# Values' bias folded into the output bias, the values' copy on ScalarE, and new places for the side work of an attention and graph-attention kernel

## The chip, the cores and the metric

One core of a Trainium2 chip runs the whole kernel. The metric is the device time of one execution in microseconds (us), of which the median of several runs is given.

## The reference

For each of 16 batches of 512 rows by 256 features, with one adjacency `adj` of 512 x 512, two layers follow each other, both with a residual and a layer norm without gain or bias:

```python
q = split_heads(h @ Wq.T + bq); k = split_heads(h @ Wk.T + bk); v = split_heads(h @ Wv.T + bv)   # 8 heads of 32
scores = where(adj == 0, -inf, q @ k.T / sqrt(32))
x = layernorm(x + (softmax(scores) @ v) @ Wo.T + bo)
h = x @ W                                    # 256 -> 128
e = leaky_relu(h @ a[0] + (h @ a[1]).T, 0.2) - 1e9 * (1 - adj)
x = layernorm(x + concat(softmax(e) @ h, h))
```

The rows of a softmax sum to one. So `bv` adds the same vector to every row of the attention's output, and `Wo @ bv` to every row behind the output product.

## The kernel before

The kernel gives each engine its own list of instructions, written by hand, and orders them among the engines by counting semaphores. A batch is one iteration: it is written out for batches 0 and 1, looped for 2 to 14 (`batches`), written out for 15, and a last iteration 16 only finishes batch 15.

**Steps.** An iteration has U = 16 steps u. A step is one head and one half of its 512 query rows, as two tiles s of 128 rows: `place(u)` gives steps 0 to 3 the first half of heads 0 to 3, steps 4 to 7 their second half, 8 to 15 the same for heads 4 to 7. For each step TensorE makes the scores (`scores`, L345 to L353, 96 rows deep: q and k are each split in a high and a low part, and three products are stacked in one), VectorE adds the mask and takes the row's minimum (`mask`, L774), ScalarE takes the exponential and its sum (`exponential`, L601), VectorE the reciprocal (L780), GpSimd scales (`normalize`, L1008), TensorE transposes (`probs_transposed`, eight transposes, L359), and ScalarE and VectorE copy one half each out of PSUM (`pt_copy0` L608, `pt_copy1` L786). The stages run ahead of the step by leads: scores by 4, masks and exponentials by 3, normalisation by 1. There are two PSUM banks for the scores and two for the transposes, so T8 of a step waits until both copies of the step before are made. Every four steps `pv` multiplies with the values (L375), and ScalarE copies the result (`ot_copy`, L627).

**Side work.** Beside the steps runs all else, in three PSUM banks m0, m1 and m2: for the next batch (a) the transposes of x, its high part by ScalarE (`x_hi`, L588) and low part by VectorE (`x_low`, L754), the products for q and k (`qk_tile`, L325 to L327), their high parts with bias by ScalarE (`qk_hi`, L595), low parts by VectorE (`qk_low`, L759), and the products for the values (`v_half`), to which VectorE adds their bias (`v_add`, L766). For this batch (b) the output product (L384), whose sum with `x_bo` (x plus the output bias, GpSimd, L1049) VectorE takes (`residual`, L794). For the batch before (c) the second layer: `edge_parts` (ScalarE, L616, L618), `leaky` (GpSimd, L1037), `edge_mask` (VectorE, L818), `edge_exponential` (ScalarE, L645), transposes (L413) and their copies (L651), product (L419).

**What sets the order.** Four tables, `pe_place` (L463), `act_place` (L676), `dve_place` (L891) and `pool_place` (L1059), give each side work a place (u, n): the step, and the point in it at which `beside(u, n)` is called in that engine's list. On TensorE point 2 is behind the transposes, 3 ahead of the first score tile, 4 between the two. Each engine takes its list in order, so an instruction that waits holds up everything behind it.

**Queues.** SP issues the loads of x, the stores of the output, and the stacking transfers (L254): for each head six transfers between SBUF tensors, three for q and three for k, once the high and low parts of its tile are ready. The scores of steps 12 to 15 are those of the next batch, so they wait for the stacks of its heads 0 to 3.

**Prologue.** The weights are loaded, transposed and split; then come q, k and v of batch 0; VectorE adds the values' bias twice, reduces W1 with a (L878), and makes the first masks; the first scores wait for the first stacks.

Of the kernel before, what the change touches and what calls it, by code (L numbers as in the profile page):

```python
# [25 lines left out]
P = 128  # L26
# [7 lines left out]
def gat_kernel(nc, x, adj, Wq, bq, Wk, bk, Wv, bv, Wo, bo, W1, a1, out):  # L34
# [21 lines left out]
    with ExitStack() as ctx:  # L56
# [17 lines left out]
        bias_v = sb("bias_v", [P, D])  # L74
# [69 lines left out]
        s_v_bias = sem("s_v_bias")  # L144
        s_o_bias = sem("s_o_bias")
# [115 lines left out]
        def _(sp):  # L261
# [15 lines left out]
            sp.dma_start(bias_v[:, :], bv.partition_broadcast(P)).then_inc(s_v_bias, 16)  # L277
# [38 lines left out]
        def _(pe):  # L316
# [146 lines left out]
            pe_place = {  # L463
# [5 lines left out]
            }  # L469

            def iteration(b, has_next, has_main, has_prev, has_late):
# [85 lines left out]
                for u in range(U):  # L557
# [15 lines left out]
                    beside(u, 4)  # L573
# [10 lines left out]
        def _(act):  # L584
# [85 lines left out]
            nc.scalar.copy(wo[:, :, :].rearrange("p c d -> p (c d)"), wo_turned).then_inc(w_hi_done, 1)  # L670
            for g in range(EXP_LEAD):
                for s in range(2):
                    exponential(g, g, s)
# [7 lines left out]
            }  # L681

            def iteration(b, has_next, has_main, has_prev, has_late):
                a, c = b + 1, b - 1

                def beside(*at):
# [10 lines left out]
                    if has_prev and at == act_place["edge0"]:  # L697
                        edge_parts(c, 0)
                    if has_next and at == act_place["q0"]:
                        qk_hi(a, 0, q_hi, 0, bias_q, m0)  # L700
                    if has_prev and at == act_place["edge1"]:
                        edge_parts(c, 1)
# [4 lines left out]
                    if has_prev and at == act_place["edge2"]:  # L707
                        edge_parts(c, 2)
                    if has_next and at == act_place["k1"]:
                        qk_hi(a, 3, k_hi, 1, bias_k, m1)  # L710
                    if has_prev and at == act_place["edge3"]:
                        edge_parts(c, 3)
                    if has_prev and at == act_place["exp0"]:
                        edge_exponential(c, 0)
                    if has_prev and at == act_place["exp1"]:
# [35 lines left out]
        def _(dve):  # L751
# [10 lines left out]

            def v_add(a, half, bank):
                wait(dve, v_done, 2 * a + half + 1)
                wait(dve, v_cur_done, C * a)
                nc.vector.tensor_tensor(v_new[:, 2 * half:2 * half + 2, :],  # L766
                                        bank[:, :].rearrange("p (t d) -> p t d", t=2),
# [365 lines left out]
```

## Time and profile before

| | us |
|---|---|
| median of 3 runs | 873.4 (872.89 to 873.74) |
| the profiled execution | 874.21 |
| its span, first to last instruction | 872.2 |
| mean granted TensorE clock | 0.982 of full speed |

The page of the profile has, per engine, the time with an instruction running. "PE" is TensorE's matmuls, "PEld" its weight loads, which overlap them. Groups of instructions name the line, what is written and what is read. In a timeline a row gives the start and the length of an instruction or of several alike; successive matmuls overlap in it, so that the distance of two starts says more than a length. The idle time in brackets is that ahead of the row, with what ended it.

### The profile page before, as it was taken

The page shows a single profiled execution, that of the slowest core. Times are in us where ns is not written, and L with a number is a line of the kernel's source. Part 1 is how long each engine was busy: PE and PEld are TensorE (multiplying, and loading weights), DVE is VectorE, ACT ScalarE, POOL GpSimd, SP SyncE. Part 2 cuts the span into 40 slices and gives each one's busy share as a digit, 9 for nine tenths or more (in the row PEclk, how much of TensorE's full clock was granted, in tenths as well). Part 3 has the DMA queues.
Part 4 walks back from the last instruction along what each step waited for, and adds up shares of the span by engine and source line. Part 5 has one row for each costly group of instructions (what it writes and reads, how often), then busy time and mean ns, then how long its engine had stood idle before and what let it go on. Part 6 is the DMA issues. An engine that isn't in the chain of part 4 may idle for free.

```text
span 872.2 us, 25394 instructions
## 1 busy us (share of the span) xinstructions
PE 836.3 (96%) x6992; PEld 696.6 (80%) x6992; DVE 758.0 (87%) x2327; ACT 752.2 (86%) x1829; POOL 635.0 (73%) x870
## 2 busy tenths in 40 slices
PE   6998999999999999999999999999999999999873
PEld 5686888888888888888888888888888888888563
DVE  5788799989989998998999899899989989998834
ACT  3876998989899898989989898998989899898933
POOL 2746667787786778778677877867787786778944
PEclk9799999999999999999999999999999999999996
DMA  6413142332314233241323324142332414232000
GB/s 197 118 47 98 40 101 60 99 95 68 100 57 102 57 100 92 66 102 57 100 59 99 93 66 101 56 102 60 99 94 64 102 57 102 60 96 74 25 26 24
DMA packets 56399, 70.15 MB, mean 80 GB/s; under 512 B 13488, under 2 KB 31536, under 8 KB 56368
## 3 DMA queue, kind: packets, MB, share of 16 engines
q1 hardware_dynamic: 55856, 68.73, 29.2%
q0 software_dynamic: 512, 1.05, 0.5%
q8 instruction: 14, 0.23, 0.1%
q14 instruction: 17, 0.14, 0.1%
HBM read 11.01 MB, written 8.39 MB: 22 GB/s over the span
## 4 chain that ended last, share of the span: by engine, by line
PE 89%; ACT 3%; SPq 3%; issue 1%; DMA 1%; DVE 1%; POOL 0%; ACTq 0%; POOLq 0%; DVEq 0%
PE pt_bank L359 24%; PE s_bank L352 14%; PE o_bank L375 13%; PE m L419 7%; PE m L384 6%; PE m L325 5%; PE m L327 5%; PE m L326 5%; PE m L400 3%; PE m L413 3%; SPq L254 3%; PE m L392 2%; PE m L320 2%; ACT probs L601 1%; PE m L407 1%
## 5 line engine op out<-in xcount | busy, mean ns | idle before, releaser
L1008 POOL TENSOR_SCALAR probs<-probs,rden 128x512 f32<-128x512 f32 x512 | 355.2, 706 | 135.3 <-DVE rden L780 133.9
L601 ACT ACTIVATE probs<-probs,row_min 128x512 f32<-128x512 f32 x512 | 381.4, 746 | 10.5 <-DVE row_min L774 10.5
L774 DVE CUSTOM_DVE_ANT_0 probs<-s_bank,mask 128x512 f32<-128x512 f32 x512 | 337.2, 683 | 38.3 <-PE s_bank L352 34.8
L359 PE MATMUL pt_bank<-ident,probs 128*128 128x128 f32 x2048 | 268.8, 274 | 2.4 <-ACT pt L608 2.3
L359 PEld LDWEIGHTS pt_bank<-ident,probs 128*128 128x128 f32 x2048 | 240.7, 141 | 28.9 <-POOL probs L1008 4.0
L352 PE MATMUL s_bank<-k_stack,q_stack 96*128 96x512 f32 x512 | 207.4, 461 | 8.2 <-DMA k_stack<-k_hi 4.2
L608 ACT COPY pt<-pt_bank 128x512 f32<-128x512 f32 x256 | 153.8, 601 | 42.4 <-PE pt_bank L359 42.2
L786 DVE COPY pt<-pt_bank 128x512 f32<-128x512 f32 x256 | 175.5, 686 | 5.8 <-PE pt_bank L359 5.5
L375 PE MATMUL o_bank<-pt,v_cur 128*32 128x256 f32 x2048 | 124.1, 383 | 0.0
L352 PEld LDWEIGHTS s_bank<-k_stack,q_stack 96*128 96x128 f32 x512 | 90.5, 192 | 40.6 <-issue 22.9
L1037 POOL TENSOR_TENSOR edge<-edge,p1t 128x512 f32<-128x512 f32 x64 | 83.3, 1303 | 37.8 <-ACT p1t L618 36.8
L601 ACT ACTIVATION_READ_ACCUMULATOR probs<-probs,row_min 128x1 f32 x512 | 110.4, 216 | 0.0
L375 PEld LDWEIGHTS o_bank<-pt,v_cur 128*32 128x32 f32 x2048 | 60.1, 110 | 44.0 <-issue 10.6
L384 PE MATMUL m<-wo,ot 128*128 128x256 f32 x256 | 65.8, 380 | 0.5 <-ACT ot L627 0.5
L419 PE MATMUL m<-h,p1t 128*128 128x128 f32 x512 | 64.1, 279 | 1.4 <-ACT p1t L651 1.4
L818 DVE CUSTOM_DVE_ANT_0 edge<-edge,mask 128x512 f32<-128x512 f32 x64 | 57.0, 913 | 9.1 <-POOL edge L1037 9.1
L419 PEld LDWEIGHTS m<-h,p1t 128*128 128x128 f32 x512 | 62.3, 196 | 3.3 <-ACT p1t L651 2.0
L1013 POOL TENSOR_TENSOR rstd<-moments,neg_half 128x2 f32<-128x2 f32 x64 | 44.9, 702 | 25.5 <-DVE neg_mean L802 25.5
L325 PE MATMUL m<-xt_hi,qkv_hi 128*128 128x512 f32 x128 | 53.1, 415 | 0.0
L645 ACT ACTIVATE edge<-edge,edge_min 128x512 f32<-128x512 f32 x64 | 50.1, 785 | 0.7 <-DVE edge_min L818 0.7
L327 PE MATMUL m<-xt_hi,qkv_lo 128*128 128x512 f32 x128 | 50.7, 396 | 0.0
L326 PE MATMUL m<-xt_lo,qkv_hi 128*128 128x512 f32 x128 | 50.5, 394 | 0.0
(79 smaller groups left out, 1277.5 us busy)
## 6 DMA issues: line engine op xcount, KB each, us to landing
q_stack<-q_hi SPq DMA_DIRECT2D x256, 64.0 KB, 2.0
k_stack<-k_hi SPq DMA_DIRECT2D x248, 64.0 KB, 2.0
x_in<-in_x_dram SPq DMA_DIRECT2D x16, 512.0 KB, 3.3
q_stack<-q_lo SPq DMA_DIRECT2D x128, 64.0 KB, 2.0
out_dram<-z SPq DMA_DIRECT2D x16, 512.0 KB, 2.9
k_stack<-k_lo SPq DMA_DIRECT2D x120, 64.0 KB, 2.0
probs<-in_adj_dram SPq DMA_DIRECT2D x1, 1024.0 KB, 7.2
k_stack<-k_hi POOLq DMA_DIRECT2D x8, 64.0 KB, 2.6
```

The source lines that it names most:

```text
L325: nc.tensor.matmul(dst, hi_w, hi_x, start=first, stop=False)
L327: return nc.tensor.matmul(dst, lo_w, hi_x, start=False, stop=last)
L352: nc.tensor.matmul(s_bank[:, s, :], q_stack[:, head, q_tile], k_stack[:, head, :], start=True, stop=True).then_inc(scores_done, 1)
L359: mm = nc.tensor.transpose(pt_bank[:, s, kt, :], probs[:, u % RING, s, kt * P:(kt + 1) * P], ident[:, :])
L375: mm = nc.tensor.matmul(o_bank[j * DH:(j + 1) * DH, 0:HALF], v_cur[:, kt, head * DH:(head + 1) * DH], pt[:, G * (quad % 2) + j, kt, :], st ...
L384: mm = nc.tensor.matmul(m0[:, i * D:(i + 1) * D], ot[:, c, rows], wo[:, c, :], start=(c == 0), stop=(c == C - 1))
L419: mm = nc.tensor.matmul(bank[:, i * P:(i + 1) * P], p1t[:, 2 * half + i, kt * P:(kt + 1) * P], h[:, kt, 0:O1], start=(kt == 0), stop=(kt = ...
L601: nc.scalar.activation(p, p, ACT.Exp, bias=row_min[:, u % RING, s:s + 1], scale=-1.0, accum_out=den[:, u % RING, s:s + 1]).then_inc(exp_do ...
L608: nc.scalar.copy(pt[:, u % (2 * G), :, 0:P], pt_bank[:, 0, :, :]).then_inc(pt0_done, 1)
L774: nc.vector.tensor_tensor_reduce(probs[:, u % RING, s, :], s_bank[:, s, :], mask0[:, 2 * place(u)[1] + s, :], 1.0, TOP, ALU.add, ALU.min, ...
L786: nc.vector.tensor_copy(pt[:, u % (2 * G), :, P:HALF], pt_bank[:, 1, :, :]).then_inc(pt1_done, 1)
L1008: nc.gpsimd.tensor_scalar(p, p, rden[:, u % RING, s:s + 1], 1.0, ALU.mult, ALU.mult).then_inc(normed, 1)
```

## The change

The values' bias is loaded in the layout of columns. In the prologue TensorE multiplies it, broadcast as the stationary operand, with `wo`, and VectorE adds the product to `bias_o` once. `v_add` is gone from VectorE; `v_copy_out` copies the values' products out on ScalarE. TensorE, VectorE and GpSimd get waits for this in the prologue. Point (u, 4) on TensorE is gone; ScalarE has new points (u, 0) and (u, 1) and no longer (u, 2). The four tables are new, and the calls in `beside` are put into the new order.

```diff
-        bias_v = sb("bias_v", [P, D])
+        bias_v = sb("bias_v", [P, C])
...
-            sp.dma_start(bias_v[:, :], bv.partition_broadcast(P)).then_inc(s_v_bias, 16)
+                sp.dma_start(bias_v[:, :], bv.rearrange("(c p) -> p c", p=P)).then_inc(s_v_bias, 16)
...
             v_half(0, m1)
             v_half(1, m2)
             pe.wait_ge(w_hi_done, 4)
+            pe.wait_ge(qk_lo_done, 4)
+            pe.wait_ge(s_v_bias, 16)
+            for k in range(C):
+                mm = nc.tensor.matmul(m0[:, 0:D], bias_v[:, k:k + 1].broadcast_to([P, P]), wo[:, k, :],
+                                      start=(k == 0), stop=(k == C - 1))
+            mm.then_inc(bias_turned, 1)
             for g in range(SCORE_LEAD):
                 for s in range(2):
                     scores(g, g, 0, s)
+            pe.wait_ge(bias_o_done, 1)
...
             pe_place = {
-                "wo_half1_tile0": (1, 2), "wo_half1_tile1": (2, 3), "pv1_half1": (3, 0), "x1_half0": (4, 0),
-                "x1_half1": (4, 4), "h": (5, 4), "x_tile0": (6, 4), "x_tile1": (7, 3), "neigh": (7, 3),
-                "q0": (9, 2), "k0": (9, 3), "q1": (10, 3), "k1": (10, 3), "v0": (11, 3), "v1": (12, 3),
-                "p1_tile0": (12, 4), "p1_tile1": (13, 3), "wo_half0_tile0": (13, 3), "wo_half0_tile1": (14, 2),
-                "p1_tile2": (14, 4), "p1_tile3": (14, 4), "pv1_half0": (15, 3),
+                "wo_half1_tile0": (1, 3), "wo_half1_tile1": (2, 3), "pv1_half1": (3, 2), "x1_half0": (3, 3),
+                "x1_half1": (4, 3), "h": (5, 3), "x_tile0": (6, 2), "x_tile1": (6, 2), "neigh": (6, 2),
+                "q0": (7, 3), "k0": (7, 3), "q1": (9, 3), "k1": (9, 3), "v0": (10, 3), "v1": (11, 2),
+                "p1_tile0": (12, 3), "p1_tile1": (13, 2), "wo_half0_tile0": (13, 3), "wo_half0_tile1": (14, 3),
+                "p1_tile2": (15, 0), "p1_tile3": (15, 2), "pv1_half0": (15, 2),
             }
...
+            def v_copy_out(a, half, bank):
+                wait(act, v_done, 2 * a + half + 1)
+                wait(act, v_cur_done, C * a)
+                nc.scalar.copy(v_new[:, 2 * half:2 * half + 2, :], bank[:, :].rearrange("p (t d) -> p t d", t=2)
+                               ).then_inc(v_new_done, 1)
...
             act_place = {
-                "x1t0": (4, 2), "x1t1": (4, 3), "h": (5, 4), "x0": (7, 2), "x1": (7, 4), "edge0": (8, 2),
-                "q0": (9, 2), "edge1": (9, 3), "k0": (9, 3), "q1": (10, 2), "edge2": (10, 3), "k1": (10, 3),
-                "edge3": (11, 3), "exp0": (12, 2), "exp1": (12, 3), "p1t0": (12, 4), "p1t1": (13, 3),
-                "exp2": (13, 3), "exp3": (13, 4), "p1t2": (14, 3), "p1t3": (15, 3),
+                "x1t0": (4, 0), "x1t1": (4, 3), "h": (5, 4), "x0": (6, 1), "x1": (6, 1), "edge0": (6, 4),
+                "edge1": (7, 1), "q0": (7, 1), "k0": (7, 1), "q1": (9, 4), "edge2": (9, 4), "edge3": (10, 0),
+                "k1": (10, 1), "exp0": (11, 1), "v0": (11, 4), "v1": (11, 4), "exp1": (12, 0), "p1t0": (13, 1),
+                "p1t1": (13, 1), "exp2": (13, 1), "exp3": (14, 1), "p1t2": (14, 1), "p1t3": (15, 3),
             }
...
+                    beside(u, 0)
                     if has_main:
                         pt_copy0(g, u, b)
+                    beside(u, 1)
                     if exponentials:
                         exponential(g + EXP_LEAD, (u + EXP_LEAD) % U, 0)
-                    beside(u, 2)
...
-            dve.wait_ge(s_v_bias, 16)
-            v_add(0, 0, m1)
-            v_add(0, 1, m2)
+            dve.wait_ge(s_o_bias, 16)
+            dve.wait_ge(bias_turned, 1)
+            nc.vector.tensor_tensor(bias_o[:, :], bias_o[:, :], m0[:, 0:D], ALU.add).then_inc(bias_o_done, 1)
...
             dve_place = {
-                "left0": (0, 1), "left_stats0": (1, 1), "residual1": (3, 1), "moments1": (3, 2),
-                "aggr1": (3, 3), "left1": (3, 4), "left_stats1": (4, 4), "left_aggr0": (5, 2), "x0": (8, 4),
-                "x1": (9, 0), "left_aggr1": (9, 1), "q0": (10, 1), "k0": (10, 2), "q1": (11, 1),
-                "edge0": (11, 4), "edge1": (11, 4), "k1": (12, 1), "v0": (13, 1), "edge2": (13, 1),
-                "v1": (13, 1), "edge3": (13, 2), "rden0": (14, 1), "rden1": (15, 0), "residual0": (15, 1),
-                "moments0": (15, 2), "aggr0": (15, 4),
+                "left0": (0, 1), "left_stats0": (1, 0), "left_aggr0": (1, 1), "residual1": (3, 1),
+                "moments1": (3, 2), "aggr1": (3, 3), "left1": (4, 1), "left_stats1": (4, 3),
+                "left_aggr1": (6, 1), "x0": (6, 4), "x1": (6, 4), "q0": (7, 4), "k0": (8, 4), "edge0": (9, 4),
+                "q1": (10, 1), "edge1": (10, 1), "k1": (11, 1), "edge2": (11, 4), "edge3": (12, 4),
+                "rden0": (13, 4), "residual0": (15, 1), "moments0": (15, 2), "aggr0": (15, 4), "rden1": (15, 4),
             }
...
             pool.wait_ge(consts_done, 2)
-            pool.wait_ge(s_o_bias, 16)
+            pool.wait_ge(bias_o_done, 1)
...
             pool_place = {
-                "norm0": (0, 1), "x_bo0": (2, 0), "x_bo1": (4, 0), "norm1": (4, 0), "late_norm0": (6, 0),
-                "v1": (7, 1), "late_norm1": (10, 0), "leaky0": (10, 0), "leaky1": (11, 0), "leaky2": (11, 1),
-                "leaky3": (12, 0), "v0": (13, 1), "z_right": (15, 1),
+                "norm0": (0, 1), "x_bo0": (2, 0), "x_bo1": (3, 1), "v1": (3, 1), "norm1": (3, 1),
+                "late_norm0": (5, 1), "late_norm1": (7, 1), "leaky0": (7, 1), "leaky1": (8, 1),
+                "leaky2": (11, 0), "leaky3": (12, 0), "z_right": (14, 0), "v0": (14, 1),
             }
```

## Rows read from the trace of the kernel before

**Rows 1.** The page, busy us of each engine (share of the span) xinstructions
```profile
PE 836.3 (96%) x6992; PEld 696.6 (80%) x6992; DVE 758.0 (87%) x2327; ACT 752.2 (86%) x1829; POOL 635.0 (73%) x870
```

**Rows 2.** Windows, start:end us | length, busy us of PE, PEld, DVE, ACT, POOL
```profile
406.28:457.25 50.97, 50.97 (x440) 42.88 (x438) 46.76 (x147) 46.63 (x115) 39.00 (x55) 1.00 0.31 82
...
452.00:471.00 19.00, 19.00 (x162) 15.07 (x161) 17.04 (x49) 18.89 (x44) 14.06 (x19) 1.00 0.24 69
```

**Rows 3.** Timeline of TensorE: start us, us, engine, line, op, out<-in, xcount
```profile
402.09 1.04 PE L359 MATMUL pt_bank<-ident,probs 128*128 128x128 f32 x8
...
405.49 1.04 PE L359 MATMUL pt_bank<-ident,probs 128*128 128x128 f32 x8
...
409.63 1.04 PE L359 MATMUL pt_bank<-ident,probs 128*128 128x128 f32 x8
...
413.76 1.04 PE L359 MATMUL pt_bank<-ident,probs 128*128 128x128 f32 x8
...
416.52 1.04 PE L359 MATMUL pt_bank<-ident,probs 128*128 128x128 f32 x8
...
434.06 1.04 PE L359 MATMUL pt_bank<-ident,probs 128*128 128x128 f32 x8
...
436.27 1.04 PE L359 MATMUL pt_bank<-ident,probs 128*128 128x128 f32 x8
...
440.26 1.04 PE L359 MATMUL pt_bank<-ident,probs 128*128 128x128 f32 x8
...
441.61 0.60 PE L392 MATMUL m<-ident,x 128*128 128x128 f32 x4
442.05 1.04 PE L359 MATMUL pt_bank<-ident,probs 128*128 128x128 f32 x8
```

**Rows 4.** Timeline of ScalarE, same columns; idle time and its releaser in brackets
```profile
440.89 0.59 ACT L608 COPY pt<-pt_bank 128x512 f32<-128x512 f32 x1 [1.99 <-PE pt_bank L359]
...
452.77 0.57 ACT L588 CAST xt_hi<-m 128x512 fp32r<-128x512 f32 x1
453.23 0.73 ACT L601 ACTIVATE probs<-probs,row_min 128x512 f32<-128x512 f32 x1
...
453.95 0.58 ACT L588 CAST xt_hi<-m 128x512 fp32r<-128x512 f32 x1
...
455.61 0.69 ACT L616 ACTIVATE edge<-m,h 128x512 f32<-128x512 f32 x1
...
456.75 0.39 ACT L627 COPY ot<-o_bank 128x256 f32<-128x256 f32 x1
...
479.56 0.64 ACT L608 COPY pt<-pt_bank 128x512 f32<-128x512 f32 x1
...
482.35 0.58 ACT L608 COPY pt<-pt_bank 128x512 f32<-128x512 f32 x1 [0.25 <-PE pt_bank L359]
```

**Rows 5.** Groups by line on VectorE, window 406.28 to 457.25: busy us, mean ns
```profile
L766 DVE TENSOR_TENSOR v_new<-m,bias_v 128x512 f32<-128x512 f32 x2 | 1.4, 682 | 0.0
```

**Rows 6.** Timelines of SP and of TensorE, end of the first batch
```profile
53.84 1.15 SPq L254 DMA_DIRECT2D q_stack<-q_hi  x2
...
68.50 1.04 PE L359 MATMUL pt_bank<-ident,probs 128*128 128x128 f32 x8
72.03 1.20 PE L352 MATMUL s_bank<-k_stack,q_stack 96*128 96x512 f32 x2 [2.50 <-DMA k_stack<-k_hi]
...
77.02 0.73 PE L352 MATMUL s_bank<-k_stack,q_stack 96*128 96x512 f32 x2
```

**Rows 7.** Windows, behind that wait, with PEclk (granted clock), DMA share, GB/s
```profile
72.00:75.50 3.50, 3.46 (x18) 2.62 (x22) 1.83 (x5) 1.30 (x3) 3.09 (x5) 0.51 0.41 103
```

**Rows 8.** Timeline of the prologue, VectorE and TensorE
```profile
19.11 0.28 DVE L878 CUSTOM_DVE_ANT_0 x1t<-w,x1t 128x128 f32<-128x128 f32 x1
...
19.85 0.70 PE L352 MATMUL s_bank<-k_stack,q_stack 96*128 96x512 f32 x2 [1.38 <-DMA k_stack<-k_lo]
```

**Rows 9.** Waits, 800 to 873 us: us in total, times, longest
```profile
PEld pt_bank L359 <- POOL probs L1008: 3.5, 4, 1.9
```

More of the change, by code:

```diff
@@ L144, in gat_kernel @@
         s_v_bias = sem("s_v_bias")
+        bias_turned = sem("bias_turned")
+        bias_o_done = sem("bias_o_done")
         s_o_bias = sem("s_o_bias")
@@ L276, in _ @@
             sp.dma_start(wo_rows, Wo.rearrange("(c p) i -> p c i", p=P)).then_inc(s_wo_rows, 16)
-            sp.dma_start(bias_v[:, :], bv.partition_broadcast(P)).then_inc(s_v_bias, 16)
+            with nc.allow_non_contiguous_dma("a small constant"):
+                sp.dma_start(bias_v[:, :], bv.rearrange("(c p) -> p c", p=P)).then_inc(s_v_bias, 16)
             sp.dma_start(bias_o[:, :], bo.partition_broadcast(P)).then_inc(s_o_bias, 16)
@@ L698, in beside @@
                         edge_parts(c, 0)
+                    if has_prev and at == act_place["edge1"]:
+                        edge_parts(c, 1)
                     if has_next and at == act_place["q0"]:
                         qk_hi(a, 0, q_hi, 0, bias_q, m0)
-                    if has_prev and at == act_place["edge1"]:
-                        edge_parts(c, 1)
                     if has_next and at == act_place["k0"]:
@@ L708, in beside @@
                         edge_parts(c, 2)
+                    if has_prev and at == act_place["edge3"]:
+                        edge_parts(c, 3)
                     if has_next and at == act_place["k1"]:
                         qk_hi(a, 3, k_hi, 1, bias_k, m1)
-                    if has_prev and at == act_place["edge3"]:
-                        edge_parts(c, 3)
                     if has_prev and at == act_place["exp0"]:
                         edge_exponential(c, 0)
+                    if has_next and at == act_place["v0"]:
+                        v_copy_out(a, 0, m0)
+                    if has_next and at == act_place["v1"]:
+                        v_copy_out(a, 1, m1)
                     if has_prev and at == act_place["exp1"]:
@@ L761, in qk_low @@
                                                ).then_inc(qk_lo_done, 1)
[L763 to L767, printed above, removed]
-                                        bias_v[:, None, :].broadcast_to([P, 2, D]), ALU.add).then_inc(v_new_done, 1)
             def mask(g, u, s):
@@ L907, in beside @@
                         left_stats(c - 1, 0)
+                    if has_late and at == dve_place["left_aggr0"]:
+                        left_moments(c - 1, 0)
                     if has_prev and at == dve_place["residual1"]:
@@ L917, in beside @@
                         left_stats(c - 1, 1)
-                    if has_late and at == dve_place["left_aggr0"]:
-                        left_moments(c - 1, 0)
+                    if has_late and at == dve_place["left_aggr1"]:
+                        left_moments(c - 1, 1)
                     if has_next and at == dve_place["x0"]:
@@ L923, in beside @@
                         x_low(a, 1, m1)
-                    if has_late and at == dve_place["left_aggr1"]:
-                        left_moments(c - 1, 1)
                     if has_next and at == dve_place["q0"]:
@@ L929, in beside @@
                         qk_low(a, 1, k_lo, k_hi, 0, bias_k, m1)
+                    if has_prev and at == dve_place["edge0"]:
+                        edge_mask(c, 0)
                     if has_next and at == dve_place["q1"]:
                         qk_low(a, 2, q_lo, q_hi, 1, bias_q, m0)
-                    if has_prev and at == dve_place["edge0"]:
-                        edge_mask(c, 0)
                     if has_prev and at == dve_place["edge1"]:
@@ L951, in beside @@
                             left_moments(c, 0)
-                    if has_prev and at == dve_place["rden1"]:
-                        layer1_reciprocal(c, 1)
                     if has_main and at == dve_place["residual0"]:
@@ L959, in beside @@
                         row_moments(b, 0)
+                    if has_prev and at == dve_place["rden1"]:
+                        layer1_reciprocal(c, 1)
                 for u in range(U):
@@ L1074, in beside @@
                         add_bo(b, 1)
+                    if has_main and at == pool_place["v1"]:
+                        v_copy(b, 1)
                     if has_prev and at == pool_place["norm1"]:
@@ L1078, in beside @@
                         second_norm(c - 1, 0)
-                    if has_main and at == pool_place["v1"]:
-                        v_copy(b, 1)
                     if has_late and at == pool_place["late_norm1"]:
@@ L1090, in beside @@
                         leaky(c, 3)
+                    if has_prev and at == pool_place["z_right"]:
+                        right_output(c)
                     if has_next and at == pool_place["v0"]:
                         v_copy(a, 0)
-                    if has_prev and at == pool_place["z_right"]:
-                        right_output(c)
                 for u in range(U):
```

7 lines of the change are left out of this document (2 added, 5 removed).

## The prediction

> **What bounds the kernel now.** I read the engine table first: TensorE is busy 836.3 of 872.2 us, with VectorE (758.0), ScalarE (752.2) and GpSimd (635.0) behind it [rows 1]. Then the busy time by stretch. The loop over the batches repeats every 50.97 us, and in one such period TensorE is busy for all of it while VectorE has 46.76, ScalarE 46.63 and GpSimd 39.00 [rows 2]. So in the loop time is bought or sold only where TensorE is made to wait. The reader should see one more thing in the same group: between 452 and 471 ScalarE is busy 18.89 of 19.00 us. It has room as an average and none in that stretch.
>
> TensorE's timeline gives the steps (a step is one u of the loop over 16). I write T8 for the eight transposes that open a step and S S for the two scores that close it. From T8 to T8, a step with nothing beside takes 440.26 to 441.61, 1.35 us; four more transposes add 0.44 (441.61 to 442.05), so T8 itself is 0.87; with the product of the values 3.40 (402.09 to 405.49); with a q and a k tile 4.14 and 4.13; with half of v 2.76; with an output tile 2.21 [rows 3].
>
> **The values' add and copy.** Removed from VectorE: two adds of 128x512 per batch, 0.68 us each [rows 5], 32 in all, some 1.3 us a batch. VectorE is not the bound and the adds hold up no matmul, so I cost the removal at zero; what it hides behind is TensorE's own 50.97 us. Added on ScalarE: two copies from PSUM per batch. A copy of that shape starts 0.46 us before the next instruction (452.77 to 453.23) [rows 4], so 0.93 us a batch. On average ScalarE would go from 46.6 to about 47.6 of 50.97 us, which is free by average and must be tested against the tight stretch.
>
> **The tight stretch, added up for the new places.** The new order of TensorE makes each step of a known kind. Measured from T8 of step 6: step 6 has both x tiles and the neighbour broadcast, 1.35 + 3 x 0.44 = 2.67; step 7 q0 and k0, 4.14; step 8 the values' product, 3.40; step 9 q1 and k1, 4.13; steps 10 and 11 half of v each, 2.76 twice; step 12 product and four transposes, 3.84; step 13 transposes and output tile, 2.65; step 14 output tile, 2.21; then four transposes, 0.44, ahead of T8 of step 15. That T8 is wanted at 29.00 us after T8 of step 6 [rows 3]. It waits for ScalarE's copy of the previous step's transposes (its bank).
>
> ScalarE's side: the copy of x tile 0 can start after T8 (0.87) and 0.63 more (T8 at 440.26, its copy at 440.89) [rows 3, 4], at 1.50. From there to that copy the new list issues, in order, 13 copies (2 of x, 7 of transposes, 2 of v, 2 of edge transposes) at 0.465; 19 exponentials (16 and 3 of the edges) at 0.71 to 0.72 (453.23 to 453.95); 4 pairs of edge parts at 1.14 (455.61 to 456.75); 4 q/k roundings at half of such a pair, 0.57; 2 copies of the heads' output, half as wide (456.75), which I take at half of a copy, 0.25 [rows 4]: 6.05 + 13.5 + 4.56 + 2.28 + 0.50 = 26.9, up to 27.1. The copy starts at 28.4 and lasts 0.64 (479.56) [rows 4], so it ends at 29.05 to 29.25; the load of T8 is wanted one transpose earlier than T8, at 28.89. TensorE would wait 0.15 to 0.35 us. In between I find none of ScalarE's inputs late, so the chain is unbroken. The list of before holds 0.93 less, and starts its x copies with ScalarE already running from earlier work: it reaches that copy in time and first runs dry at 482.35 [rows 4].
>
> Two smaller waits fall inside the same stretch and so are paid once, not twice. The x tiles stand only one step ahead of q0, where they stood two to three ahead: x copy, then VectorE's two subtractions, end about 0.05 us after q0's load is wanted. And half 1 of v waits for the low part of k1, whose high part ScalarE writes only at 16.5 after the start (after the copy of step 10): about 0.15 us. I take 0.2 us a batch as the whole wait, less the 0.02 or so by which the reordered list packs closer (fewer side works between the two scores). 14 batches have both a next and a previous one: 14 x 0.17 = +2.4 us. The ends: -0.3 (no wait at all), +7 (0.5 us each).
>
> **The stacking transfers.** q0 and k0 move from step 9 to step 7 and their low parts from step 10 to steps 7 and 8, so SP's queue of stacking transfers (six for a head) starts earlier. In the first batch it starts at 53.84, and TensorE waits for the fourth head: T8 at 68.50 takes 0.87, but the scores begin at 72.03, released by a stacking transfer [rows 6]: 2.7 us lost. By the steps above the low part of k0 would be ready some 2.8 us earlier (two steps of about 1.9 us less the bunched q/k work and the delays below), so the fourth head lands as the scores want it: -2.7. The clock also falls to half behind that wait (0.51 from 72.0 to 75.5) [rows 7]; scores, transposes and values' product take 72.03 to 77.02, 4.99 us [rows 6], against 3.40 at full rate: -1.6, as the wait that preceded the fall is gone. Ends for the two together: 0 and -4.5. In later batches the stacks have more room, worth nothing since nothing waits for them there.
>
> x tiles so near q0 cost the first batch more, as there is little else on TensorE: about +0.4.
>
> **The prologue.** Removed: two adds on VectorE. Added: two matmuls of 256 columns at some 0.22 each, an add of half the width (0.3), their waits, and on ScalarE two copies where it has nothing to do (its exponentials come after the first masks, and those after W1's reductions). The matmuls stand behind v where TensorE idles anyway for the first stacks, 1.38 us of it before 19.85 [rows 8]: free. VectorE now waits for them, until about 19.15, adds, and begins W1's reductions at 19.5 where it began at 19.11 [rows 8]; the first masks come after these, so +0.4 us. Ends 0 and +1. bias_v's load becomes 256 single elements, needed 10 us after its issue: 0. The waits of TensorE and GpSimd for the new bias come after its add is done: 0. It costs more only if that load came after 18 us.
>
> **The last batches.** In the last batch with scores GpSimd's bunch of leaky work makes T8 wait (3.5 us, four times, in the whole end) [rows 9]. The new places spread it over steps 7, 8, 11, 12, but ScalarE's list is as long as before. I take -0.5, between -2 and +1.5. The drain behind it keeps its order: 0.
>
> **Sum.** -2.7 - 1.6 + 0.4 + 0.4 + 2.4 - 0.5 = -1.6 us. The profiled execution took 874.2 (span 872.2 and 2.0 around it), 0.8 above the median of the three runs, 873.4; applied to the median: **871.8 us**.
>
> **A rule weighed.** The rows say both engines that could carry the values' copy are about equally full, and that ScalarE alone has a stretch without room. The Trainium skill (Perfetto Trace Analysis, Optimizing Scalar/DVE Operations) says that moving work to ScalarE may make sense if VectorE is saturated. By that rule the move is not called for here, VectorE being at 87% (758.0 of 872.2), and what it brings by itself is ScalarE's wait alone; the gain by which my sum comes out ahead is that of the stacks. A sum that goes with the rule is rival 3 below, worked out there from rows.
>
> **Rivals.** (1) ScalarE is never late: my 26.9 against 28.89 misses by 0.15, well within what a few exponentials or a longer step would shift. Then 14 x -0.02 stands for +2.4: -4.3, 869.1. For it: before, the chain ran with room; TensorE's steps with product and transposes are put together, not read. (2) Slower: ScalarE's list binds harder. Its place is T8 of step 15 (and the low part of k1 before half 1 of v); its price 0.5 us in each of 14 batches, +7.0 for +2.4: +3.0, 876.4. It decides from about 0.4 us a batch on, that is if ScalarE's list runs 1% longer than I added it, or VectorE's masks stand in front of it. For it: all terms I have are starts without any waits. (3) The stacks still arrive late, because the queue's pace and not its start binds; then -4.3 is missing, +2.7, 876.1. Against it: six transfers a head, all started earlier. That the fold brings nothing by itself is my forecast already.
>
> **How the numbers follow.** Forecast 0.42, never late 0.28, ScalarE binds 0.18, stacks late 0.12. What a measurement can tell is 0.2%, 1.75 us: faster is below 871.65, slower above 875.15. The forecast's own spread (869.9 to 874.5) lies half in either: 0.20 faster, 0.20 same, 0.02 slower. Never late is nearly all faster (0.27, 0.01); ScalarE binds 0.14 slower and 0.04 same; stacks late 0.07 slower and 0.05 same. Together faster 0.47, same 0.30, slower 0.23. The range reaches from never late to binding: 868.0 to 877.0.
>
> **What would show it.** Right: the period between a batch's first q matmul is 51.1 to 51.2 us; T8 of step 15 or half 1 of v has a short wait on a copy or the low part of k1; no wait on k_stack near 70 us and no half clock there; the first mask some 0.4 us later. Wrong: a period of 50.9 (then faster), above 51.4 (then slower), or new waits of T8 on GpSimd's normalisation.

## The result and the profile after

The changed kernel takes 889.6 us (median of 4 runs, 888.6 to 890.4) against 873.6 (872.9 to 876.8) for the kernel before: ratio 1.0175, 95% interval 1.0153 to 1.0196, so it is slower. The forecast was 871.8 in a range of 868 to 877. The profiled execution spans 887.8 us, 15.6 more than the one before.

The page's engine table, answering to [rows 1]:

```profile
PE 853.3 (96%) x6996; PEld 697.4 (79%) x6996; DVE 734.5 (83%) x2296; ACT 774.3 (87%) x1861; POOL 628.2 (71%) x870
```

TensorE still has 96% of the span, but 17 us more of it. VectorE lost 23.5 us, ScalarE gained 22.1. Neither sum says where the time went. (In this kernel the lines of the scores, transposes, masks and copies have other numbers: L359 is now L362, L352 is L355, L774 is L790, L786 is L802, L608 is L624.) The windows view of one period, from T8 to T8 of the ninth batch, answers to [rows 2] (columns as there):

```profile
438.17:490.14 51.97, 51.86 (x437) 42.83 (x436) 45.12 (x142) 47.99 (x118) 38.58 (x53) 1.00 0.31 81
```

A period is 51.97 us where it was 50.97. TensorE's "busy" 51.86 of it does not mean that it works all that time: short waits fall inside the modelled durations. They are seen by adding steps. TensorE's timeline, T8 of steps 0 to 2, 4, 5, 11, 12, 14 and 15 of that batch, with v's first matmul at 475.38 and four transposes at 486.03:

```profile
438.17 1.04 PE L362 MATMUL pt_bank<-ident,probs 128*128 128x128 f32 x8
...
441.57 1.04 PE L362 MATMUL pt_bank<-ident,probs 128*128 128x128 f32 x8
...
444.31 1.04 PE L362 MATMUL pt_bank<-ident,probs 128*128 128x128 f32 x8
...
450.09 1.21 PE L362 MATMUL pt_bank<-ident,probs 128*128 128x128 f32 x8
...
454.05 1.04 PE L362 MATMUL pt_bank<-ident,probs 128*128 128x128 f32 x8
...
474.37 1.04 PE L362 MATMUL pt_bank<-ident,probs 128*128 128x128 f32 x8
475.38 0.39 PE L328 MATMUL m<-qkv_hi,xt_hi 128*128 128x256 f32 x1
...
477.38 1.04 PE L362 MATMUL pt_bank<-ident,probs 128*128 128x128 f32 x8
...
483.82 1.04 PE L362 MATMUL pt_bank<-ident,probs 128*128 128x128 f32 x8
...
486.03 0.60 PE L416 MATMUL m<-ident,edge 128*128 128x128 f32 x4
486.55 1.06 PE L362 MATMUL pt_bank<-ident,probs 128*128 128x128 f32 x8
```

Each step against its kind [rows 3]: step 1 (an output tile) lasts 2.74 for 2.20; step 4 3.96 for 3.85; step 7 4.19 for 4.14; step 11 (half of v) 3.01 for 2.77, and its first matmul of v stands 1.01 behind T8, not 0.87 or less; step 14 2.73 for 2.65, its excess between the four transposes at 486.03 (0.44) and T8 at 486.55. All others are within 0.02 us of their kind's length, or shorter. Excess 0.54 + 0.11 + 0.05 + 0.24 + 0.08 = 1.02 us, and the period grew by 1.00 (50.97 to 51.97).

By stretch, before and after: until the first T8 27.05 and 29.04; first batch 45.98 and 44.27; second 51.81 and 53.35; 13 periods 662.6 and 675.3; from T8 of the last batch 84.8 and 85.8. So +2.0 - 1.7 + 1.5 + 12.7 + 1.0 = +15.5 us.

Step 1 is the largest term. VectorE's timeline over steps 0 and 1 (T8 at 438.17 and 441.57):

```profile
438.27 0.17 DVE L796 RECIPROCAL rden<-den 128x2 f32<-128x2 f32 x1 [0.29 <-ACT probs L617]
438.55 0.61 DVE L848 SCALAR_TENSOR_TENSOR z<-m,rden,x 128x128 f32<-128x128 f32 x2
...
440.30 0.68 DVE L802 COPY pt<-pt_bank 128x512 f32<-128x512 f32 x1
440.90 0.74 DVE L855 BATCH_NORM_STATS2 stats<-z 128x6 f32<-128x256 f32 x2
...
441.62 0.34 DVE L860 BATCH_NORM_AGGREGATE moments<-stats 128x2 f32<-128x6 f32 x2
442.12 0.53 DVE L817 TENSOR_SCALAR moments<-moments 128x2 f32<-128x2 f32 x1
...
442.62 0.68 DVE L790 CUSTOM_DVE_ANT_0 probs<-s_bank,mask 128x512 f32<-128x512 f32 x1
```

VectorE starts step 0 late: its reciprocal (438.27) waits for an exponential, and the left output (438.55) stands behind it. From there on it is idle for 0.15 us in all, ahead of 442.12. Between the bank copy at 440.30 and the next mask at 442.62 stand the left statistics (440.90) and, new in this step, their aggregation (from 441.62 on). TensorE's next scores wait for that mask. The waits over the whole execution agree (us in total, times, longest); the kernel after first, with the wait of the values' product for the low part of k1, then the kernel before:

```profile
PEld s_bank L355 <- DVE row_min L790: 22.0, 53, 1.0
...
PEld m L328 <- DVE k_lo L782: 3.1, 14, 0.2
```

```profile
PEld s_bank L352 <- DVE row_min L774: 6.4, 24, 1.1
```

### The profile page after: what moved, and what is told of

It is laid out like the page before. It is cut to its first block, busy times and chain, and to the rows that moved or that the text cites. A ratio compares the mean times of both kernels' runs of the same rounds, so it can differ in the third digit from the quotient of the medians.

```text
span 887.8 us, 25405 instructions
## 1 busy us (share of the span) xinstructions
PE 853.3 (96%) x6996; PEld 697.4 (79%) x6996; DVE 734.5 (83%) x2296; ACT 774.3 (87%) x1861; POOL 628.2 (71%) x870
## 3 DMA queue, kind: packets, MB, share of 16 engines
q0 software_dynamic: 512, 1.05, 0.5%
## 4 chain that ended last, share of the span: by engine, by line
PE 84%; DVE 6%; issue 5%; SPq 1%; DMA 1%; ACT 1%; POOL 1%; DVEq 1%; POOLq 0%; ACTq 0%
PE pt_bank L362 23%; PE s_bank L355 13%; PE o_bank L378 11%; PE m L422 6%; PE m L328 5%; PE m L330 5%; PE m L329 5%; PE m L387 5%; PE m L416 4%; PE m L403 3%; PE m L395 2%; DVE probs L790 2%; PE m L323 1%; DVE pt L802 1%; SPq L256 1%
## 5 line engine op out<-in xcount | busy, mean ns | idle before, releaser
L1019 POOL TENSOR_SCALAR probs<-probs,rden 128x512 f32<-128x512 f32 x512 | 348.6, 693 | 190.4 <-DVE rden L796 189.8
L617 ACT ACTIVATE probs<-probs,row_min 128x512 f32<-128x512 f32 x512 | 386.3, 776 | 24.7 <-DVE row_min L790 24.7
L790 DVE CUSTOM_DVE_ANT_0 probs<-s_bank,mask 128x512 f32<-128x512 f32 x512 | 332.0, 680 | 50.0 <-PE s_bank L355 49.6
L362 PE MATMUL pt_bank<-ident,probs 128*128 128x128 f32 x2048 | 271.8, 275 | 2.4 <-DVE pt L802 1.1
L362 PEld LDWEIGHTS pt_bank<-ident,probs 128*128 128x128 f32 x2048 | 240.2, 142 | 38.8 <-issue 4.8
L355 PE MATMUL s_bank<-k_stack,q_stack 96*128 96x512 f32 x512 | 192.2, 449 | 7.9 <-DVE row_min L790 4.3
L802 DVE COPY pt<-pt_bank 128x512 f32<-128x512 f32 x256 | 174.6, 682 | 5.6 <-PE pt_bank L362 5.6
L624 ACT COPY pt<-pt_bank 128x512 f32<-128x512 f32 x256 | 163.0, 637 | 16.5 <-PE pt_bank L362 15.2
L617 ACT ACTIVATION_READ_ACCUMULATOR probs<-probs,row_min 128x1 f32 x512 | 126.0, 246 | 0.0
L355 PEld LDWEIGHTS s_bank<-k_stack,q_stack 96*128 96x128 f32 x512 | 86.4, 192 | 41.4 <-DVE row_min L790 22.0
L782 DVE SCALAR_TENSOR_TENSOR q_lo<-m,bias_q,q_hi 128x512 fp32r<-128x512 f32 x32 | 24.0, 751 | 43.5 <-ACT q_hi L605 43.5
L834 DVE CUSTOM_DVE_ANT_0 edge<-edge,mask 128x512 f32<-128x512 f32 x64 | 49.5, 776 | 7.6 <-POOL edge L1048 7.6
L661 ACT ACTIVATE edge<-edge,edge_min 128x512 f32<-128x512 f32 x64 | 54.2, 846 | 0.7 <-DVE edge_min L834 0.7
L330 PE MATMUL m<-xt_hi,qkv_lo 128*128 128x512 f32 x128 | 50.9, 398 | 0.0
```

The source lines that it names most:

```text
L330: return nc.tensor.matmul(dst, lo_w, hi_x, start=False, stop=last)
L355: nc.tensor.matmul(s_bank[:, s, :], q_stack[:, head, q_tile], k_stack[:, head, :], start=True, stop=True).then_inc(scores_done, 1)
L362: mm = nc.tensor.transpose(pt_bank[:, s, kt, :], probs[:, u % RING, s, kt * P:(kt + 1) * P], ident[:, :])
L617: nc.scalar.activation(p, p, ACT.Exp, bias=row_min[:, u % RING, s:s + 1], scale=-1.0, accum_out=den[:, u % RING, s:s + 1]).then_inc(exp_do ...
L624: nc.scalar.copy(pt[:, u % (2 * G), :, 0:P], pt_bank[:, 0, :, :]).then_inc(pt0_done, 1)
L790: nc.vector.tensor_tensor_reduce(probs[:, u % RING, s, :], s_bank[:, s, :], mask0[:, 2 * place(u)[1] + s, :], 1.0, TOP, ALU.add, ALU.min, ...
```

## The experiments

"Period" below is a later batch's, and the length of a step is from T8 to T8, both in the profiled execution; "places" are the new positions of the side work. Times are medians, ratios are against runs of the kernel before made in the same set, with medians of 874.3, 874.0 and 874.9 us. aggr0_first, aggr0_step2, edge3_late and bias_last ran once each (887.2, 889.9, 890.8 and 888.5 us) and are read by their profiles alone.

**The two halves of the change.** fold_alone keeps the old places, with ScalarE's copies of v there; places_alone has the new places and VectorE's adds.

```diff
 fold_alone, on the kernel before:
-            v_add(0, 0, m1)
+                nc.scalar.copy(v_new[:, 2 * half:2 * half + 2, :], ...)
+                "v0": (11, 4), "v1": (12, 4),     ScalarE
 places_alone, on the kernel after:
-                "v0": (11, 4), "v1": (11, 4),     ScalarE
+                "v0": (12, 1), "v1": (12, 1),     VectorE adds bias_v
```

> The kernel before with only the fold: bias product in the prologue, values copied by ScalarE at (11,4) and (12,4) of the old places. Theory ScalarE (its added copies are what costs): one more wait of TensorE in every batch, the period rises from 50.97 to 51.3 or more, total above 878. Theory places (the loss is in the new places, on VectorE above all): ScalarE had 1.5 us in hand at the loop's turn and spends 0.93 of it, the period stays at 50.97 to 51.1 us, total 873 to 876 with up to 2 us for the prologue.

> The changed kernel without the fold: its new places, but VectorE adds the bias to the values, at (12,1). Theory places: steps 1 and 11 keep their waits (2.74 and 3.02 us from transposes to transposes), only step 14 loses its 0.08; period 51.8 to 51.95, total 886 to 889. Theory ScalarE: with 0.93 us less for ScalarE a batch the waits go, period 51.2 or less, total below 880.

Measured: fold_alone 885.5 us, 1.0127 (1.0110 to 1.0144), period 51.70; places_alone 883.3, 1.0105 (1.0086 to 1.0124), period 51.66. Each half alone is a loss, and the two don't add up: 0.73 and 0.69 us a period apart, 1.00 together. fold_alone came out as the theory on ScalarE has it. places_alone fell between its two expectations: step 1 keeps a wait without the fold, but a shorter one (2.54 us, 2.74 with it), and step 11 keeps its own (3.06). In the old places the second copy of v falls into ScalarE's list where edge exponentials stand already. ScalarE's timeline there, then TensorE's:

```profile
477.81 0.66 ACT L612 COPY v_new<-m 128x512 f32<-128x512 f32 x1
...
478.75 0.69 ACT L625 COPY pt<-pt_bank 128x512 f32<-128x512 f32 x1
...
478.61 0.63 PE L416 MATMUL m<-ident,edge 128*128 128x128 f32 x4 [0.35 <-ACT v_new L612]
```

The copy of v at 477.81 makes the four transposes at 478.61 wait, and the bank copy behind it (478.75) comes late for the next T8: step 13 is 3.19 for 2.65, step 15 3.29 for 3.13. The rest of this section is on the places.

**The left aggregation.** Three kernels, each the changed one with one entry of VectorE's table altered:

```diff
-                "left_aggr0": (1, 1)
+                "left_aggr0": (5, 2)     aggr0_late, its old place
+                "left_aggr0": (1, 0)     aggr0_first
+                "left_aggr0": (2, 1)     aggr0_step2
```

> The changed kernel with one place put back: VectorE's aggregation of the left statistics of half 0 from (1,1) to (5,2), where it was. Theory VectorE: step 1 goes from 2.74 to 2.21 us in batches 2 to 14, period 51.45, total 889.6 - 7 = 882.5. Rival (step 1 is late because VectorE is already late from step 0, by residual, statistics and left output): step 1 stays above 2.5, total above 886.

> The changed kernel with the same aggregation at (1,0): still in step 1, the same work, but ahead of the reciprocal that releases GpSimd's normalisation, so that its two small operations between SBUF tensors no longer run beside GpSimd. Theory shared port (the operation on 128x2 elements lasts 0.53 us there, 0.17 elsewhere, because GpSimd holds something VectorE needs): chain of aggregation 1.0 -> 0.55 us, step 1 at 2.3 to 2.4, period 51.55 to 51.65, total 884. Theory amount of work: step 1 stays at 2.74, total 889.5.

> The changed kernel with the left aggregation of half 0 (some 1.06 us of VectorE) at the start of step 2 in place of step 1. Theory 'amount' (what counts is VectorE's work between T8 of step 0 and T8 of step 3, whatever its order): step 1 falls to 2.2 to 2.3, step 2 rises from 2.20 to 2.5 to 2.7, period 51.6 to 51.9. Rival 'place' (only step 1 is short of time, as it starts late from the turn of the loop): steps 1 and 2 both at 2.2, period 51.40.

Measured: aggr0_late 880.3 us, 1.0064 (1.0048 to 1.0081), step 1 2.21, period 51.40. That one entry is 9.3 us between the medians. Between the two profiled executions it is 8.1: 7.2 in the 13 periods, 1.6 by a lower clock in the second batch of the changed kernel (last section) and 1.4 at the end, less 2.0 that aggr0_late lost up to the end of the first batch. What the entry costs is read from the periods, 7.2 us. aggr0_first: step 1 2.79, period 52.06; aggr0_step2: step 1 2.22, but step 2 2.49 and step 4 4.30, period 52.09. VectorE in aggr0_late, then in aggr0_first (T8 of step 0 at 435.42 and 435.80; L817 is one of the aggregation's small operations):

```profile
438.95 0.69 DVE L790 CUSTOM_DVE_ANT_0 probs<-s_bank,mask 128x512 f32<-128x512 f32 x1
```

```profile
439.75 0.17 DVE L817 TENSOR_SCALAR moments<-moments 128x2 f32<-128x2 f32 x1
...
440.29 0.69 DVE L790 CUSTOM_DVE_ANT_0 probs<-s_bank,mask 128x512 f32<-128x512 f32 x1 [0.20 <-PE pt_bank L362]
```

In aggr0_late the mask starts 3.53 us after T8 of step 0; in the changed kernel 4.45; in aggr0_first 4.49, although the small operation L817, 0.53 us long beside GpSimd's normalisation in the changed kernel, is 0.17 here, with GpSimd idle. So the shorter row by itself brings nothing: the reciprocal now stands behind it, and 0.20 us of idle time stand ahead of the mask. The trace names T8 for that idle time, but by the code this mask waits for the transposes of step 0, long done, so what held it stays open. aggr0_step2 shows that the amount of VectorE's work between two T8 is what counts: moved one step on, the same 1.06 us delays steps 2 and 4 in its turn, 0.69 a period above aggr0_late, more than in step 1 and more than was expected. Step 5 has room for it.

**ScalarE's chain.** edge3_late puts the edge parts of tile 3 behind the exponentials of step 10, so that the high part of k1 is written earlier; aggr0_edge3 does both moves.

```diff
-                "edge3": (10, 0),
+                "edge3": (10, 4),
```

> The changed kernel with ScalarE's edge parts of tile 3 after the second exponential of step 10 in place of its start, so that the high part of k1 is written 1.14 us earlier. Theory 'separate waits' (half 1 of v waits for the low part of k1, late by itself): step 11 falls from 3.02 to 2.79 us, step 14 stays at 2.73, period 51.97 - 0.23 = 51.74. Theory 'paid once' (ScalarE's unbroken chain; a wait removed here comes back at T8 of step 15): step 11 falls to 2.79 and step 14 rises to 2.88 to 2.96, period 51.9 to 51.97. If the low part of k1 is late for VectorE's sake and not ScalarE's, step 11 stays at 3.0.

> The changed kernel with the left aggregation of half 0 in step 5 and ScalarE's edge parts of tile 3 late in step 10. Theory 'separate waits': period 51.97 - 0.57 - 0.23 = 51.17, steps 1 and 11 at 2.21 and 2.79; time 880.3 - 14 x 0.23 = 877 us, 1.003 to 1.005 of the kernel before. Theory 'paid once': step 14 grows by what step 11 loses, period 51.35 to 51.40, 880 us, as with the aggregation alone.

Measured: edge3_late period 51.98 (889.0 span), step 11 2.80, step 14 2.96; aggr0_edge3 880.6 us, 1.0069 (1.0048 to 1.0091), period 51.41. TensorE in edge3_late:

```profile
474.83 1.04 PE L362 MATMUL pt_bank<-ident,probs 128*128 128x128 f32 x8
475.63 0.39 PE L328 MATMUL m<-qkv_hi,xt_hi 128*128 128x256 f32 x1
...
477.64 1.04 PE L362 MATMUL pt_bank<-ident,probs 128*128 128x128 f32 x8
...
486.30 0.60 PE L416 MATMUL m<-ident,edge 128*128 128x128 f32 x4
487.03 1.07 PE L362 MATMUL pt_bank<-ident,probs 128*128 128x128 f32 x8
```

The first matmul of v now stands 0.80 behind T8 (474.83) and step 11 has its kind's length, but T8 at 487.03 comes 0.73 behind the transposes at 486.30 that take 0.44. The wait of 0.24 did not go, it moved 3 steps on. "Paid once" holds to 0.01 us of a period: it is one unbroken list on ScalarE, 0.3 us a batch too long. ScalarE's own timeline shows it unbroken: in the changed kernel no idle time of 0.02 us or more stands between its first x copy at 458.70 and 489, and none between 459.18 and 489 in edge3_late. The copy that frees the bank for T8 of step 15, in the changed kernel:

```profile
485.70 0.71 ACT L624 COPY pt<-pt_bank 128x512 f32<-128x512 f32 x1
```

It ends at 486.41, and T8 follows at 486.55.

**GpSimd's bunch, and the fold's price.** three_moved also shifts GpSimd's second sum of x and output bias; the names with "adds" have VectorE's adds in place of the fold; v1 puts GpSimd's copy of the values' second half back in step 7.

```diff
-                "x_bo1": (3, 1)
+                "x_bo1": (4, 0)     three_moved, three_moved_adds
-                "v1": (3, 1)
+                "v1": (7, 1)        two_moved_adds_v1, GpSimd
```

> The same two moves, and GpSimd's sum of x and the output bias for half 1 in step 4 in place of step 3. Theory 'step 4 is late for GpSimd's and VectorE's shared work': step 4 of batch 1 falls from 5.05 to 4.1, step 4 of the later batches from 3.91 to 3.85, period 51.11, time 877 - 1 - 0.8 = 875 us, 1.001 to 1.003. Rival (the residual then waits for the later sum): step 4 rises to 4.2 or more, period 51.4 or more, 880 us. If nothing of step 4 hangs on it: 877 us.

> The new places without the fold (values' bias added by VectorE), and the same three moves. Theory 'three groups put too early or too close make the whole loss of the places': 51.66 - 0.33 (step 1) - 0.30 (step 11) - 0.08 (step 4) = 50.95 to 51.0 us a period; time 883.3 - 14 x 0.69 - 1 = 872.5 us, 0.998 to 1.000 of the kernel before, the first batch's 1.7 us being the gain left. Rival (VectorE is short of time over steps 10 to 13 with the adds, whatever the order): step 11 or 13 stays 0.3 above its kind, period 51.3, 877 us.

> The new places with the values' bias added by VectorE, the left aggregation of half 0 in step 5 and ScalarE's edge parts of tile 3 late in step 10; GpSimd's sum of x and output bias stays in step 3. Against the same without the fold's removal (aggr0_edge3: period 51.41, 880.6 us) it prices the fold in the new places. Theory: ScalarE's 0.93 us a batch is all that T8 of step 15 waits for, so step 14 falls from 2.98 to 2.64 us, step 5 is 3.14, period 51.34 - 0.29 = 51.05; time 880.6 - 14 x 0.36 - 0.4 = 875 us, 1.000 to 1.002 of the kernel before. Rival (VectorE's adds take elsewhere what ScalarE gives back): period 51.3 to 51.4, 878 to 880 us.

> The same, with GpSimd's copy of the values' second half back in step 7. Theory 'GpSimd's bunch of three in step 3 makes step 4 late': step 4 falls from 3.93 to 3.85 us, in batch 1 from 5.05 to 4.0, period 50.97, 873 us, 0.998 to 1.000 of the kernel before. Rival (nothing of step 4 hangs on that copy): period 51.05 and batch 1 as it was, 875 us. If the first norm of half 1 then comes too early for its input, step 4 or 5 is longer by up to 0.3.

Measured:

```
kernel              us      ratio (interval)           period  step 4  5     11    14
aggr0_edge3         880.6   1.0069 (1.0048 to 1.0091)  51.41   3.91   3.14  2.78  2.98
three_moved         885.2   1.0122 (1.0100 to 1.0144)  51.71   3.93   3.43  2.80  2.97
three_moved_adds    877.7   1.0038 (1.0026 to 1.0050)  51.34   3.90   3.44  2.85  2.64
two_moved_adds      874.9   0.9995 (0.9979 to 1.0011)  51.05   3.90   3.15  2.83  2.64
two_moved_adds_v1   874.3   0.9995 (0.9985 to 1.0006)  51.13   3.79   3.14  2.98  2.64
```

The later sum of x makes step 5 0.29 longer and shortens only the second batch's step 4 (5.05 to 4.30): a miss of both theories as to the place. three_moved_adds came near its rival's 51.3 us by luck: not steps 11 and 13 hold the excess (2.85 and 2.65), but step 5. Without the fold step 14 has its kind's length. So the fold costs 51.41 - 51.05 = 0.36 us a batch in the new places and 5.8 us between the medians (0.74% by the ratios), though it takes 1.3 us a batch off VectorE. GpSimd's copy of v accounts for 0.11 of step 4, but with the copy in step 7 the gain is given back in step 11 (2.83 to 2.98), where 50.97 and 873 us had been expected. Neither of the last two kernels differs from the kernel before by more than can be measured. Their periods are still 0.08 and 0.16 us above the 50.97 of the kernel before, 1.1 and 1.8 us over 13 periods; the shorter first batch (44.5 for 45.98) and second batch (51.4 and 50.9 for 51.8) pay for that and for a longer end.

**The prologue.** bias_last makes VectorE's add into the output bias behind the first masks.

```diff
-            nc.vector.tensor_tensor(bias_o[:, :], bias_o[:, :], m0[:, 0:D], ALU.add)     ahead of W1's reductions
...
                     mask(g, g, s)
+            dve.wait_ge(bias_turned, 1)
+            nc.vector.tensor_tensor(bias_o[:, :], bias_o[:, :], m0[:, 0:D], ALU.add)
```

> The changed kernel with VectorE's add into the output bias after the first masks in place of ahead of W1's reductions. Theory 'the fold costs the prologue what VectorE waits and adds there': from the start of the last q/k products of the prologue (16.83 us in the changed kernel) to T8 of the first step it was 12.2 us, in the kernel before 11.7; it falls to 11.7 to 11.8. Rival 'the matmuls and waits on TensorE cost it': stays at 12.2. Period unchanged at 51.97.

Measured: 12.77 us from the last q and k products (16.41) to T8 (29.18), longer than either theory has it. Period 51.97. Of a head's six stacking transfers SP issues four in the prologue, so its 16th is the last of the fourth head. First the kernel before (SP's first and 16th stacking transfer, VectorE's first mask, the scores ahead of the first T8), then the same of the changed kernel, then bias_last without the first transfer (at 14.64):

```profile
13.60 1.23 SPq L254 DMA_DIRECT2D q_stack<-q_hi  x2
...
20.93 0.68 DVE L774 CUSTOM_DVE_ANT_0 probs<-s_bank,mask 128x512 f32<-128x512 f32 x1
...
23.13 0.59 SPq L254 DMA_DIRECT2D k_stack<-k_hi  x1
...
26.03 1.22 PE L352 MATMUL s_bank<-k_stack,q_stack 96*128 96x512 f32 x2 [1.14 <-DMA k_stack<-k_hi]
```

```profile
15.07 1.23 SPq L256 DMA_DIRECT2D q_stack<-q_hi  x2
...
24.73 0.60 SPq L256 DMA_DIRECT2D k_stack<-k_hi  x1
...
23.11 0.68 DVE L790 CUSTOM_DVE_ANT_0 probs<-s_bank,mask 128x512 f32<-128x512 f32 x1
...
28.00 1.22 PE L355 MATMUL s_bank<-k_stack,q_stack 96*128 96x512 f32 x2 [1.02 <-DMA k_stack<-k_hi]
```

```profile
24.32 0.59 SPq L256 DMA_DIRECT2D k_stack<-k_hi  x1
...
21.57 0.69 DVE L790 CUSTOM_DVE_ANT_0 probs<-s_bank,mask 128x512 f32<-128x512 f32 x1 [2.74 <-PE s_bank L355]
...
27.99 1.22 PE L355 MATMUL s_bank<-k_stack,q_stack 96*128 96x512 f32 x2 [1.38 <-DMA k_stack<-k_hi]
```

The scores ahead of the first T8 are released by a stacking transfer in all three, 2.9, 3.3 and 3.7 us after SP issued it. bias_last has its first mask 1.5 us earlier than the changed kernel and gains nothing. From SP's first stacking transfer to T8 it is 13.5 to 13.7 us in the five kernels without the fold and 13.9 to 14.5 in the nine with it: about 0.5 us, and which part of the fold makes it stays open. The remaining 1.5 us between the two profiled executions is the later start of the queue (13.60 and 15.07). One load ahead of it, that of Wk, took 3.9 us to land before and 5.6 after; that it is this load isn't shown. Over the fold's nine kernels that start lies between 13.8 and 16.6, over the other five between 13.6 and 14.2, so part of it differs from run to run; whether the fold moves it too isn't settled.

## Why the prediction was wrong

**The failed step is VectorE's list, which was never added up.** The prediction costed the removal of two adds at zero, took VectorE as having room by its average, and added ScalarE's list alone, item by item. VectorE's moves to other steps, the left aggregation from step 5 to step 1 first of all, stand in no term; VectorE's masks have one clause in the second rival. Added up as ScalarE's list was, it shows: VectorE works from the left output at 438.55 on with 0.15 us idle, the two masks from 442.62 end at 443.9 (0.61 and 0.68), and the scores into the banks that they free must stand before T8 of step 2, which would be due at 441.57 + 2.20 = 443.77. Measured: 0.54 us in the step, 0.57 in the period (51.97 to 51.40 in aggr0_late), 7.2 us over the 13 periods, nearly half of the 15.5.

**ScalarE's tight stretch** was right in mechanism, and in that it is paid once: T8 of step 15 or half 1 of v, 0.15 to 0.35 us foreseen, 0.32 found (0.24 and 0.08; 0.31 in one place in edge3_late). The term of 0.17 was undersized, by 0.15 a batch, 2 us. The prediction had also not seen that the late exponentials hold VectorE at the loop's turn: the left output starts 0.38 after T8 with the fold, and 0.16 in two_moved_adds (T8 there at 429.93):

```profile
430.09 0.61 DVE L834 SCALAR_TENSOR_TENSOR z<-m,rden,x 128x128 f32<-128x128 f32 x2
```

This makes step 1 last 2.74 instead of the 2.54 of places_alone, so of the half microsecond 0.34 is there without the fold and 0.20 comes with it. The later start alone costs nothing: aggr0_late has it too (0.38), and its step 1 lasts 2.21.

**Rule weighed.** With the fold, the same places cost 5.8 us more, though VectorE's share falls from 86% (two_moved_adds) to 84% (aggr0_edge3). The Trainium skill (Perfetto Trace Analysis, Optimizing Scalar/DVE Operations) says that moving work to ScalarE may make sense if VectorE is saturated. By its share VectorE wasn't, and the move lost: these rows agree.

**The stacks.** Foreseen -4.3 us, of which -1.6 for the clock. Step 15 of the first batch went from 4.53 to 2.78, step 0 of the second from 4.56 to 3.40: -2.9. The wait on k_stack near 70 us and the half clock there are gone, as foreseen (the granted clock is 1.00 from 70 to 75.5 us). But in the profiled execution a stretch at half clock stands 14 us later in its place (last section) and costs as much, 1.6 us. What was missed is what comes next, in TensorE's timeline:

```profile
70.53 1.04 PE L362 MATMUL pt_bank<-ident,probs 128*128 128x128 f32 x8
71.80 0.47 PE L355 MATMUL s_bank<-k_stack,q_stack 96*128 96x512 f32 x1 [0.23 <-DVE row_min L790]
72.97 0.50 PE L355 MATMUL s_bank<-k_stack,q_stack 96*128 96x512 f32 x1 [0.70 <-DVE row_min L790]
73.30 1.04 PE L362 MATMUL pt_bank<-ident,probs 128*128 128x128 f32 x8
```

Both scores of this light step now wait for VectorE's masks (0.23 and 0.70), so that it ends 1.4 us above TensorE's 1.35.

**GpSimd.** The prediction costed its moves at nothing in the loop. Its three works in a row in step 3 delay step 4 by 0.11 each batch; with one of them, the copy of v, moved away the 0.11 are gone (3.90 and 3.79 in the table). In the second batch step 4 lasts 6.66 us for 3.89 before, 1.6 of it by the clock; TensorE, then VectorE's L817, then GpSimd's sum of x and output bias and its copy of v:

```profile
83.89 0.60 PE L362 MATMUL pt_bank<-ident,probs 128*128 128x128 f32 x4
85.55 0.72 PE L362 MATMUL pt_bank<-ident,probs 128*128 128x128 f32 x4 [1.05 <-DVE pt L802]
```

```profile
83.81 0.93 DVE L817 TENSOR_SCALAR moments<-moments 128x2 f32<-128x2 f32 x1
```

```profile
82.88 1.28 POOL L1060 TENSOR_TENSOR x_bo<-x_in,bias_o 128x512 f32<-128x512 f32 x1
84.09 0.63 POOL L1013 COPY v_cur<-v_new 128x512 f32<-128x512 f32 x1
```

L817 lasts 0.93 us, 0.17 where GpSimd is idle, and puts off the bank copy behind it, for which T8's second half waits (1.05). It ends at 84.74, with GpSimd's copy of v (84.72) and not with the sum (84.16), so both of GpSimd's works are in its way. In the changed kernel's step 1 it ends with a GpSimd instruction too (442.65 and 442.62). Without the copy of v there, in two_moved_adds_v1, the step takes 4.52 for 5.06. The Trainium skill (SBUF — State Buffer, Who interferes with whom) states that VectorE and GpSimd share a pair of ports under an exclusive lock; the two lengths of L817, and the end of the long one, agree.

**The others.** q0 so near the x tiles: 4.62 for 4.14 in the first batch, +0.48 for a forecast of 0.4; 0.05 later, as foreseen. The prologue's step (first masks 0.4 later, so T8 0.4 later) failed: the masks came 2.2 later (20.93 and 23.11), 1.5 of it with the whole prologue, and T8 hangs on the stacking transfers. The last batches: -0.5 foreseen, +1.0 measured; -0.3 in aggr0_late and +1.1 in aggr0_edge3, so what makes it stays open. Of what was to show it wrong, "a period above 51.4" came true. The second rival named the side and VectorE's masks, but priced ScalarE alone, at 0.5 us; its 876.4 was not far enough.

## What to carry to other kernels

When a schedule is redrawn, add up each engine's list between two fixed points of the bounding engine, and for every engine, not for the one that gained work: here an engine at 83% over the span had a step with half a microsecond too much. A wait that disappears where it was removed and returns three steps later points to an unbroken list on another engine; shorten the list, not the wait. Where work is moved from an engine that has room in that stretch to one that has none, it costs even if the sum of both falls.

## What the runs showed that was not expected

The clock. In the second batch TensorE waits as above; windows over the wait and over what follows it (PEclk behind the parenthesis of GpSimd), in the changed kernel and then in aggr0_late:

```profile
82.00:85.50 3.50, 1.92 (x13) 1.29 (x11) 3.35 (x13) 2.86 (x7) 3.23 (x5) 1.00 0.38 94
85.50:90.00 4.50, 4.45 (x40) 2.20 (x41) 1.86 (x6) 1.07 (x3) 3.95 (x7) 0.62 0.40 131
```

```profile
84.00:87.50 3.50, 1.95 (x14) 1.32 (x11) 3.35 (x13) 2.89 (x7) 3.23 (x5) 1.00 0.34 82
87.50:92.00 4.50, 4.40 (x52) 3.21 (x53) 2.78 (x10) 2.47 (x7) 4.00 (x7) 1.00 0.41 128
```

TensorE is busy 1.92 and 1.95 of 3.50 us with the same gaps, and behind it the granted clock is 0.62 in one and 1.00 in the other. From 85.90 to 89.40 it is 0.51, the lower of its two levels (1.2 GHz). At the lower clock the step took 6.66 (6.68 in edge3_late), otherwise 5.05 (5.02 in bias_last, whose loop is that of the changed kernel): 1.6 us that hang on more than that stretch's activity. The Trainium skill (TensorE: Matmul & The Clock Gate, Why this matters for your kernels) names idle gaps of TensorE between matmuls as what takes the clock down, but longer gaps than these, of which the longest is 1.05 us in one and 1.07 in the other. The fall in the changed kernel came behind such short gaps all the same, and in aggr0_late it did not come.
